# Slot phase with source matrices made evenly and wider slot products; layers take the blocks from both ends of the sort in turn

## The diff under test

1. Order: the sorted blocks are placed last, first, last but one, second, and so on, so V runs 4, 39, 5, 22, 5, 20, ... A block of many gathers is followed by one of few.
2. The slot phase has 18 units and 14 scattered blocks (before 17 and 16). `byk` is stored with the 65 values of a column side by side, a product takes 102 columns instead of 65 (the 37 more are not used), five products share a bank instead of seven, the one-hots have four buffers instead of three and are compared two steps ahead.
3. The steps that make source matrices are dealt out evenly over the unit's 55 steps. Compares run two waves behind the casts. The one-hot matrices go out in three stores per block, each with its own semaphore, instead of one, and lie in memory as one row of 20,736 bytes per partition instead of eight parts.

```diff
-SCATTERED = 16
+SCATTERED = 14
+        self.sorted = [d // 2 if d % 2 else self.ND - 1 - d // 2 for d in range(self.ND)]
+        self.place = [self.sorted.index(b) for b in range(self.ND)]
+        self.V = [OVER[b] for b in self.sorted]
+        self.put = self.place[-SCATTERED:]
+        rest = self.place[:-SCATTERED]
+        self.matched = [(rest[0],)] + list(zip(rest[1::2], rest[2::2]))
-    dram("ohd", [S.ND, OH_PARTS, 128, 128 * S.ones[-1] // OH_PARTS], BF16)
+    dram("ohd", [S.ND, 128, 128 * S.ones[-1]], BF16)
...
-            byk = sb("byk", [128, 65, 128], FP32, yc)
+            WIDE = 102
+            byk = sb("byk", [128, 128 * 65 + WIDE - 65], FP32, yc)
+            byk3 = byk[:, 0:128 * 65].rearrange("p (d f) -> p f d", f=65)
...
             def spread(u):
-                for a in range(0, 128, 7):
-                    n = min(7, 128 - a)
+                starts = list(range(0, 128, 5))
+                def slots(i):
...
+                for i in (0, 1):
+                    slots(i)
+                for i, a in enumerate(starts):
+                    n, g = min(5, 128 - a), first + i
+                    if i + 2 < len(starts):
+                        slots(i + 2)
                     PE.wait_ge(ve_s, k["hot"][g])
...
-                            q = PE.matmul(b[0:mp, 65 * j:65 * j + 65], hot[0:kp, g % 3, j, 0:mp],
-                                          byk[0:kp, :, a + j], start=True, stop=True)
+                            q = PE.matmul(b[0:mp, WIDE * j:WIDE * j + WIDE],
+                                          hot[0:kp, g % 4, j, 0:mp],
+                                          byk[0:kp, at_d:at_d + WIDE], start=True, stop=True)
...
-                    if then:
-                        compare(d, *then)
+                    if len(then) == 2 or then and not four:
+                        compare(d, *then.pop(0))
...
-                if four[0] == 0 and "last" in at["oh"]:
-                    awaits(VE, at["oh"]["last"])
+                part = max(i for i in range(3) if pieces[i] <= four[0])
+                if four[0] == pieces[part] and part in at["oh"]:
+                    awaits(VE, at["oh"][part])
...
-                    for i, _ in enumerate(spread(u)):
-                        for _ in range(1 + i % 2):
-                            next(making, None)
+                for _ in spread(u):
+                    make()            # next(making) whenever a share adds up to one
...
+                share = 1.1 * (len(units[u]) * per + put * (per + 2)) / steps
...
-                        oh[:, d % 2, :].rearrange("p (c w) -> p c w", c=OH_PARTS),
-                        T["ohd"][d].rearrange("c p w -> p c w")))
+                        oh[:, d % 2, :], T["ohd"][d]))
```

More of the change, by code:

```diff
@@ L24 @@
         12, 11, 11, 11, 11, 11, 10, 10, 10, 10, 9, 9, 9, 9, 8, 8, 8, 8, 7, 7, 7, 6, 6, 5, 5, 4)
-OH_PARTS = 8
-EDGES = (64,) + (54,) * 2 + (50,) * 2 + (48,) * 4 + (46,) * 8 + (44,) * 8 + (42,) * 8 + (40,) * 16
-SCATTERED = 16
+EDGES = (64,) + (54,) * 2 + (50,) * 2 + (48,) * 4 + (46,) * 8 + (44,) * 8 + (42,) * 8 + (42,) * 2 + (40,) * 14
+SCATTERED = 14
 class Shapes:
@@ L61, in __init__ @@
         assert self.ND % 8 == 1 and self.G == 29
-        self.V = OVER
-        self.K = EDGES
+        self.sorted = [d // 2 if d % 2 else self.ND - 1 - d // 2 for d in range(self.ND)]
+        self.place = [self.sorted.index(b) for b in range(self.ND)]
+        self.V = [OVER[b] for b in self.sorted]
+        self.K = [EDGES[b] for b in self.sorted]
         self.S = [self.G + v for v in self.V]
@@ L77, in __init__ @@
         self.at = [128 * sum(self.S[:d]) for d in range(self.ND + 1)]
-        self.put = list(range(self.ND - SCATTERED, self.ND))
+        self.put = self.place[-SCATTERED:]
+        rest = self.place[:-SCATTERED]
+        self.matched = [(rest[0],)] + list(zip(rest[1::2], rest[2::2]))
         assert SCATTERED % 2 == 0 and len({self.K[d] for d in self.put}) == 1
@@ L662, in prepare @@
                 vwait(k)
-                V(VE.tensor_copy(ni[:, 2, :], rank))
+                q = V(VE.tensor_copy(ni[:, 0, :], rank))
+                vwait(k)
+                k_back = V(VE.tensor_scalar(rl, rank, 128.0 * (ND // 2) - 0.5, None, ALU.is_gt))
+                vwait(q)
+                k = V(VE.tensor_scalar(ni[:, 1, :], ni[:, 0, :], 7, None, ALU.logical_shift_right))
+                vwait(k)
+                k = V(VE.tensor_scalar(cf, ni[:, 1, :], -512.0, 128.0 * (2 * ND - 3), ALU.mult,
+                                       ALU.add))
+                q = V(VE.scalar_tensor_tensor(tmp[:, :], ni[:, 1, :], 128.0, rank, ALU.mult,
+                                              ALU.add))
+                vwait(max(k, k_back))
+                k = V(VE.tensor_tensor(cf, cf, rl, ALU.mult))
+                vwait(max(k, q))
+                V(VE.scalar_tensor_tensor(ni[:, 2, :], tmp[:, :], 128.0, cf, ALU.add, ALU.add))
                 for i, v in enumerate((rp, deg, nodes, ov)):
@@ L734, in lay @@
             P, V, A = fresh()
-            units = S.units[:-SCATTERED // 2]
+            units = S.matched
             last = len(units) - 1
@@ L748, in lay @@
             edge = sb("edge", [128, 2, 64 * max(KP + MP)], FP32, yc)
-            byk = sb("byk", [128, 65, 128], FP32, yc)
-            hot = zpw[:, :, :].rearrange("p b c -> p (b c)")[:, 0:21 * max(MP)].rearrange(
-                "p (r d s) -> p r d s", r=3, d=7)
+            WIDE = 102
+            byk = sb("byk", [128, 128 * 65 + WIDE - 65], FP32, yc)
+            byk3 = byk[:, 0:128 * 65].rearrange("p (d f) -> p f d", f=65)
+            hot = zpw[:, :, :].rearrange("p b c -> p (b c)")[:, 0:20 * max(MP)].rearrange(
+                "p (r d s) -> p r d s", r=4, d=5)
             bys = sb("bys", [128, 128, 65], FP32, yc)
@@ L761, in lay @@
             cm_l, ed_l = ([Landed(s) for s in gq_s[a:a + 2]] for a in (4, 8))
-            zg_l, oh_l = Landed(gq_s[6]), Landed(st_s[3])
+            zg_l, oh_l = Landed(gq_s[6]), [Landed(s) for s in st_s[1:4]]
             KS, half = S.K[S.put[0]], S.K[S.put[0]] // 2
@@ L775, in lay @@
             prows = zpw[:, :, :].rearrange("p b c -> p (b c)")[
-                :, 21 * max(MP):21 * max(MP) + 128 * half].rearrange("p (h w) -> p h w", h=2)
+                :, 20 * max(MP):20 * max(MP) + 128 * half].rearrange("p (h w) -> p h w", h=2)
             pcode = sb("pcode", [128, 64], FP32, yc)
@@ L787, in lay @@
             k_idb = V(VE.tensor_copy(idb[:, :], ident))
+            k_byk = V(VE.memset(byk[:, 128 * 65:], 0.0))
             k_rph = V(VE.tensor_scalar(rph[:, :], srt[:, :, 0], float(half), None, ALU.add))
@@ L799, in lay @@
             fours += [list(range(a, min(a + 4, G))) for a in range(S.first, G, 4)]
+            pieces = [0, 13, S.first]
             def fetch(u):
@@ L814, in fetch @@
                         bass.IndirectOffsetOnAxis(ap=rpi[:, d:d + 1], axis=0)))
-                for i, d in enumerate(units[u]):
+                for d in units[u]:
+                    own, i = S.where[d]
                     at["z"] = zg_l(GP.indirect_dma_start(
-                        z[:, u, 64 * i:64 * i + 64], None, T["zraw"],
+                        z[:, own, 64 * i:64 * i + 64], None, T["zraw"],
                         bass.IndirectOffsetOnAxis(ap=dci[:, d:d + 1], axis=0)))
@@ L853, in turn_codes @@
                 PE.wait_ge(ve_s, q)
-                for c, to in ((0, kct[0:KP[u], :]), (1, byk[0:KP[u], 64, :])):
+                for c, to in ((0, kct[0:KP[u], :]), (1, byk3[0:KP[u], 64, :])):
                     last_use = []
@@ L873, in work @@
                                              rows[:, :, f + j], ident)
-                        return q, lambda b: b[0:KP[u], :]
+                        return q, lambda b: b[0:KP[u], :].rearrange("p (f d) -> p f d", f=4)
                     w = [(pe_s, k["spread"][u - 1])] if u else []
-                    _, k["byk"] = fill(work, byk[0:KP[u], f:f + 4, :].rearrange(
-                        "p f d -> p (f d)"), *w)
+                    _, k["byk"] = fill(work, byk3[0:KP[u], f:f + 4, :], *w)
                     yield
@@ L884, in spread @@
                 VE.wait_ge(ae_s, k["kct"][u])
-                for a in range(0, 128, 7):
-                    n = min(7, 128 - a)
-                    g = n_hot[0]
+                starts = list(range(0, 128, 5))
+                first = n_hot[0]
+                def slots(i):
+                    a, g = starts[i], n_hot[0]
+                    n = min(5, 128 - a)
                     n_hot[0] += 1
-                    if g >= 3:
-                        VE.wait_ge(pe_s, k["put"][g - 3])
+                    if g >= 4:
+                        VE.wait_ge(pe_s, k["put"][g - 4])
@@ L891, in spread @@
                     k["hot"][g] = V(VE.tensor_tensor(
-                        hot[0:kp, g % 3, 0:n, 0:mp],
+                        hot[0:kp, g % 4, 0:n, 0:mp],
                         iota1[0:kp, None, 0:mp].broadcast_to([kp, n, mp]),
```

(82 more changed lines are left out.)

## The program it belongs to

```python
msg = relu(h[src] + edge_attr) + 1e-7          # per edge
m = msg * t
ex = exp(m - segment_max(m, dst)[dst])
denom = segment_sum(ex, dst)
agg = segment_sum(msg * ex / (denom[dst] + 1e-16), dst)
z = relu(layernorm((h + agg) @ w1 + b1)) ; out = z @ w2 + b2
```

## Where the time went without the edit

| | |
|---|---|
| median of 3 runs | 6920.81 us (6912.74 to 6924.76) |
| the profiled execution's own time | 6915.27 us |
| its span | 6909.8 us |
| busy: PE, PEld | 5038.8 us (73%), 3758.1 us (54%) |
| busy: DVE, ACT | 4788.3 us (69%), 1507.8 us (22%) |
| busy: POOL | 4052.4 us (59%) |
| gathers of over slots (L1223, POOL) | 2392, 2727.0 us busy |
| slot products (L901, PE) | 675.7 us busy, 412.0 us idle before them |

### Its profile

How to read it: one execution, slowest core, us unless ns; L and a number is a source line. 1 busy time by engine, 2 the same in 40 slices (tenths; PEclk the granted TensorE clock), 3 DMA queues, 4 the chain that set the end, 5 groups by cost and what they waited for, 6 DMA issues and landing times. The chain is left out here.

```text
span 6909.8 us, 147343 instructions
## 1 busy us (share of the span) xinstructions
PE 5038.8 (73%) x62705; PEld 3758.1 (54%) x62706; DVE 4788.3 (69%) x10911; ACT 1507.8 (22%) x2339; POOL 4052.4 (59%) x3592
## 2 busy tenths in 40 slices
PE   6708676666666477888667888847788884778887
PEld 5607566665665345656445565634555652455565
DVE  9723444444444478989757899847799894778988
ACT  3304343343443111111111111101111110111111
POOL 3156535454644577765277775438776535777753
PEclk9956565665665688999878999978899997889998
DMA  9944434443443755666365666555666655556663
GB/s 370 418 121 148 160 150 150 156 161 140 172 153 123 213 192 191 212 226 223 119 200 188 204 220 225 209 140 167 202 209 224 215 184 154 172 195 204 226 217 131
DMA packets 511407, 1327.14 MB, mean 192 GB/s; under 512 B 133298, under 2 KB 136548, under 8 KB 475028
## 3 DMA queue, kind: packets, MB, share of 16 engines
q1 hardware_dynamic: 368852, 1059.16, 42.0%
q0 software_dynamic: 126768, 202.90, 11.4%
q10 hardware_dynamic: 15120, 55.50, 2.0%
HBM read 1022.06 MB, written 295.23 MB: 191 GB/s over the span
## 5 line engine op out<-in xcount | busy, mean ns | idle before, releaser
L1223 POOL DMA_INDIRECT gb<-ztab,ovi x2392 | 2727.0, 1140 | 905.5 <-issue 714.0
L1321 PE MATMUL bank<-ep_mid,keep 128*128 128x512 f32 (+3 forms) x3138 | 1469.7, 628 | 110.4 <-DVE ep_mid L1311 110.2
L1238 PE MATMUL bank<-zpw,oh_mid 128*128 128x64 bf16 x35721 | 1081.2, 194 | 135.2 <-DMA oh_mid<-ohd 110.7
L1238 PEld LDWEIGHTS bank<-zpw,oh_mid 128*128 128x128 bf16 x35721 | 1075.9, 99 | 176.7 <-issue 167.0
L1321 PEld LDWEIGHTS bank<-ep_mid,keep 128*128 128x128 f32 x3138 | 645.3, 209 | 899.8 <-issue 741.6
L1071 POOL DMA_INDIRECT ecell<-zpw,ptg x640 | 713.3, 1115 | 494.1 <-DVE kc L848 301.8
L901 PE MATMUL bank<-byk,zpw 92*86 92x65 f32 (+11 forms) x4352 | 675.7, 333 | 412.0 <-DVE zpw L891 387.2
L901 PEld LDWEIGHTS bank<-byk,zpw 92*86 92x86 f32 (+11 forms) x4352 | 637.7, 253 | 454.2 <-DVE zpw L891 426.6
L1287 ACT ACTIVATE cm<-top_x,nt 128x64 f32<-128x64 f32 x196 | 68.2, 348 | 2566.3 <-DVE top_x L1281 2566.3
L1255 DVE TENSOR_TENSOR xb<-bank,xb 128x512 f32<-128x512 f32 (+1 forms) x784 | 495.4, 635 | 121.5 <-DMA xb<-ecell 120.7
L1452 POOL DMA_INDIRECT ztab<-zb,wri x147 | 186.4, 1268 | 623.9 <-DVE mx L1276 434.1
(11 more groups left out here) (233 smaller groups left out, 6626.7 us busy)
## 6 DMA issues: line engine op xcount, KB each, us to landing
oh_mid<-ohd SPq DMA_DIRECT2D x147, 2592.0 KB
ohd<-oh_lay SPq DMA_DIRECT2D x49, 2592.0 KB
oh_last<-ohd SPq DMA_DIRECT2D x49, 2592.0 KB
ea_in<-in_ea SPq DMA_DIRECT2D x101, 512.0 KB, 8.4
enc<-es_out ACTq DMA_DIRECT2D x101, 512.0 KB
gb<-ztab,ovi POOLq DMA_INDIRECT x2392
xb<-ecell SPq DMA_DIRECT2D x20, 1280.0 KB
xb<-ecell SPq DMA_DIRECT2D x16, 1344.0 KB
```

The source lines that it names most:

```text
L1223: at["g"][d] = ga_l[d % 2](GP.indirect_dma_start(gb[d % 2][:, 64 * v:64 * v + 64], None, T["ztab"], bass.IndirectOffsetOnAxis(ap=ovi[:, i: ...
L1238: q = PE.matmul(gps[j % n_gp][:, 64 * (s % 8):64 * (s % 8) + 64], oh[:, d % 2, at_oh:at_oh + 128], zp[:, b, 64 * part:64 * part + 64], sta ...
L1321: q = PE.matmul(both[d % 2][:, 0:w], ident, rows[:, 128 * (c - a):128 * (c - a) + w], start=(c == 0), stop=(c + 4 >= S.S[d]), skip_group_c ...
```

## Timing with the edit

The kernel now needs 6.6% less time.

The changed kernel takes 6461.8 us (median of 8 runs, 6457.7 to 6470.3) against 6922.1 us before: ratio 0.9338, 95% interval 0.9327 to 0.9349, so 460 us less. The profiled execution has a span of 6469.2 us.

A forecast was written before the change was run, and what follows sets the result against it. Layers were taken as paced by GpSimd's gathers early and VectorE later, the slot phase by TensorE's waits and granted clock. 6921 - 280 (layers) - 310 (slot phase) = 6330 us, 8 in 10 between 6130 and 6540.

The forecast's parts named there:

- The forecast of 310 us for the slot phase: Slot phase: 17 units of 101 us become 18 of 73, 400 us gained, 310 after losses to new waits.
- the deduction: Slot phase: part of the 400 us gained is lost to new waits on scatters and stores, leaving 310.
- TensorE's wait for the matrices' codes: Slot phase: 7 us per unit, counted with some 25 us for one-hots; about 27 us of these should go.
- TensorE that no longer pauses may get the layers' clock: Slot phase: without pauses TensorE may be granted 0.87 to 0.94; a unit then falls to about 68 us, 490 us gained.
- both branches of the forecast: Slot phase: a unit takes 88 us at clock 0.6, 130 us gained, or about 68 us at the layers' clock, 490 gained.
- The step that charged the wider product 14 us per unit at an unchanged clock: Slot products: 102 columns cost about 0.215 us against 0.159 at 65, 14 us per unit if the clock stays 0.6.
- nearly all of the gathers' wait should go, 280 us gained: Layers: of VectorE's 396.7 us wait before adding over slots, roughly 20 us per layer stays; 280 us gained, 70 per layer.
- The feared other side: Layers: new matrix layout loads slower, 3 us at each of 196 block steps, wider products at low clock; about 7,100 us; slower 0.04.

## Review

### Why the prediction was right in direction and 132 us too low

The forecast was 6330 us (6130 to 6540), as 310 us from the slot phase and 280 us from the layers; measured were 6461.8 us, 460 us less than before.

**Main cause of the gain: in the slot phase, VectorE no longer waits for the store of a block's source matrices.** The slot phase, which puts the edges into slots and makes the one-hot source matrices, gave 331 us. With the split stores alone (three per block, a semaphore each, and the matrices as one row per partition) the kernel before fell from 6925.5 to 6696.3 us, so this one part gives 229 of the 460 us. In the kernel before, VectorE waited 278 us for that store from the second unit (a pair of blocks) to the last, and of the 387 us that TensorE waited for the one-hots of its slot products, 194 us fell into that time (VectorE's idle times laid over TensorE's). VectorE took its instructions in order, so a one-hot that was ready to be made stood behind a compare that was not: in one place the compare waited 8.26 us for the store, and TensorE had no product for 6.47 us. The Trainium skill, TensorE: Matmul & The Clock Gate, section "Architectural detail: the array is 16× 32×32, not 1× 128×128", calls VectorE's queue strictly first in, first out; the trace agrees, with these 8.26 and 6.47 us. That the split and not the layout took the wait away was read from the times of the stores and was not tried alone.

**The forecast of 310 us for the slot phase is met in part by luck.** It took 73 us per unit, a middle between 88 us at the old clock and 68 us at the layers' clock, which makes 400 us, and took off 90 us for new waits without a row that shows them. A unit measured 78 us (43.9 us of products and 33.8 us between them); 17 units of 101 us less 18 of 78 are 313 us. So a unit that was forecast 5 us too short and the deduction cancel. In two things a unit differed from the forecast: TensorE's wait for the matrices' codes, counted as nearly gone, was still 109 us in all (123 before), and ScalarE's copies into `byk`, a term that the forecast did not have, took 1.16 us instead of 0.68 us each at 92x512, 16 per unit, in the new layout.

**The rest of the slot phase, about 100 us, has no single owner that was found.** Undoing the lead of the one-hots cost 13 us and undoing the even dealing 12 us, both with intervals that overlap that of the changed kernel. Without the lead, TensorE waited 57 us more for one-hots and 48 us less for the matrices' codes; with the old dealing it waited more, and its products ran at a higher granted clock (638.6 us of records instead of 697.1). The late compares, the layout of `byk` and the numbers of units and of scattered blocks were not tried alone.

**Step "TensorE that no longer pauses may get the layers' clock": half right.** The granted clock in the stretches of products was 0.83 to 0.85 in the second to fifth unit, but only 0.57 to 0.71 in the later ones; before the change it was 0.51 to 0.58. From one unit to the next the second to fifth took 66 to 73 us and the sixth to seventeenth 81 us on average, so both branches of the forecast (68 and 88 us) came nearly as priced, one after the other. The missing pauses alone did not raise the clock: with products of 65 columns instead of 102 it was 0.50 to 0.60 in all units, and in one of them TensorE was busy 43.8 of 45.4 us and still granted 0.50, the lower of its two levels (1.2 of 2.4 GHz). The width cost as much as it brought: with 65 columns the kernel took 6444.3 us, 18 us less. The step that charged the wider product 14 us per unit at an unchanged clock was right: in the first unit, granted 0.50 with either width, it cost 14.3 us. In the second to fifth unit the higher clock paid back more than that (137.6 us of products in all against 187.8 with 65 columns), later less. Why the clock fell after the fifth unit was not settled; the dealing bears on it, since with the old one it was 0.63 to 0.87 from the second unit on. The Trainium skill, TensorE: Matmul & The Clock Gate, section "What's actually happening", says that activity releases a throttle that is on by default; the trace has both levels (1.00 from 150 to 300 us of the changed kernel, 0.50 in that unit) but agrees only in part, since the lower one also stands where TensorE was busy for 97% of the stretch by the profile.

**Step "nearly all of the gathers' wait should go, 280 us gained": this one failed.** VectorE waited for GpSimd's gathers of over slots, and blocks of many gathers (heavy) and few (light) were to alternate so that it need not. The first half held: the wait fell from 396.7 to 107.4 us, 27 us per layer at the block with 39 gathers (20 were forecast). The error was to book the end of a wait as time gained: the layers gave 110 us. The order that levels the gathers also sets every light block after a heavy one, and the node step asks TensorE for its second linear in the light block. There VectorE is soon done, while TensorE still has the heavy block's sums (16.9 us behind the block of 39 gathers) and the next block's 243 products (7.25 us) in its queue. The wait for the second linear grew from 194.6 to 355.2 us, and the order as a whole was worth 117 us: undone alone, the kernel took 6578.8 us. That the place is the cause was shown by the other parity, with heavy blocks at even places: the wait fell to 125.7 us and the time to 6299.1 us. There the four layers take 4,334 us, 280 less than before the change. That is the size that had been forecast for the order, but it came another way: the gathers' wait gave 251 us, the wait for the second linear, which the forecast did not touch, 69, and other waits took some 40 back.

**The feared other side did not come.** It was that the one-row layout of the matrices would load slower, 3 us per block. TensorE's wait for the matrices was about where it was (112.4 us after, 110.7 us before, in the first three layers).

### What to carry to other kernels

When a profile says that an engine waits for another, ask what the other engine's queue was doing meanwhile: a wait for a one-hot was really a wait for a store. When unequal blocks are interleaved to level one engine, write down, for each of the two kinds of block, what stands ahead in every in-order queue at each point where engines meet; the parity of the interleaving can matter more than the interleaving (163 us here against 117). Undoing one part of a change at a time can show little (13 and 12 us here), because a wait moves to another place or another cost falls; adding one part alone to the old kernel shows more (229 us).

### What the runs showed of the hardware that was not expected

- TensorE can be busy 97% of a stretch by the profile (43.83 of 45.40 us, products of 65 columns in fp32) and be granted the lower clock throughout (0.50, 1.2 GHz). With 102 columns that unit was granted 0.57 and took 50.3 us; the third unit was granted 0.83 and took 35.2 us, against 0.57 and 47.4 us with 65 columns. Over all units the records took about as long (697.1 us for 4,608 of 102 columns, 680.6 us for as many of 65).
- A ScalarE copy of 92x512 fp32 values took 0.68 us on average where it wrote rows of 128 side by side, and 1.16 us where it wrote them 65 values apart.
- With the split stores and the one-row layout alone (a block's matrices loaded as rows of 20,736 bytes per partition instead of 2,592) the DMA packets of the whole program fell from 511,407 to 306,000. The bytes stayed (1,327 MB), and the layers did not get shorter (4,632 us against 4,614).
